# A mixture-of-experts kernel: one-hots compared a set at a time in half precision, token products moved and split

### What does this kernel compute?

```python
def reference(x, ...):
    xn = layernorm(x)
    s = attn(xn, ...)                      # a chunked recurrence
    g = silu(ffn(xn, ...))
    return x + s * g

def ffn(flat, gate_W, w1_e, w3_e, w2_e, w1_s, w3_s, w2_s):
    probs = softmax(flat @ gate_W.T)
    top_v, top_i = top_k(probs, 2)
    gates = zeros((T, 8)).at[arange(T)[:, None], top_i].set(top_v)
    out_e = (silu(flat @ w1_e) * (flat @ w3_e)) @ w2_e      # 8 experts
    shared = mean over 8 of (silu(flat @ w1_s) * (flat @ w3_s)) @ w2_s
    return 0.5 * shared + 0.5 * sum(gates * out_e)
```

### Which lines change?

The lane and block numbers are kept in half precision, each written twice side by side, so that the comparison of a whole set of eight runs over pairs. Lane sets are all built on VectorE, one half later than the block set. The token products come one half later, four of a set on ScalarE (ahead of the high part) and four on VectorE. From half 12 to 43 the low parts alternate, even halves on GpSimd and odd ones on VectorE.

```diff
-        block_f, lane_f = [take([P, NT, 2]) for i in range(2)]
+        block16, lane16 = [take([P, SETS, LANES, 2], F16) for i in range(2)]
+        count16 = take([P, NBLK], F16)
...
-        POOL_LOWS = 2 * FIRST - 4
+        def low_on_pool(i):
+            return i < LOWS_FIRST or (i < 2 * FIRST - 4 and i % 2 == 0)
+        LOWS_FIRST = 12
...
                 # GpSimd
             for i in range(2 * FIRST):
-                if i < POOL_LOWS:
+                if low_on_pool(i):
                     pool_first_low(i)
-                for n in pool_lanes(i):
-                    pool_lane(n)
...
                 # ScalarE
             def act_tokens(m):
                 A.wait_ge(sem["hot_block"], m + 1)
-                for k in range(2):
-                    half = hot_block[:, m % BLOCK_SETS, k * LANES // 2:(k + 1) * LANES // 2, :]
-                    A.mul(half, half, C("token")[:, 16 * k + m:16 * k + m + 1]).then_inc(sem["hot_token"], 1)
+                half = hot_block[:, m % BLOCK_SETS, 0:FOUR, :]
+                A.mul(half, half, C("token")[:, m:m + 1]).then_inc(sem["hot_token_a"], 1)
...
+                    for m in block_sets(2 * v + h - 1):
+                        act_tokens(m)
                     act_split(v, h)
-                    for m in block_sets(2 * v + h):
-                        act_tokens(m)
...
                 # VectorE
-                V.tensor_copy(lane_f[:, :, :], lane_i[:, :, :]).then_inc(sem["lanes"], 1)
-                V.tensor_copy(block_f[:, :, :], block_i[:, :, :]).then_inc(sem["blocks"], 1)
+                for a, b, name in ((block16, block_i, "blocks"), (lane16, lane_i, "lanes")):
+                    for d in range(2):
+                        V.tensor_copy(a[:, :, :, d].rearrange("p t (k g) -> p t k g", k=2),
+                                      b.rearrange("p (g t) k -> p t k g", t=SETS)).then_inc(sem[name], 1)
...
-                V.tensor_tensor(hot_block[:, m % BLOCK_SETS, :, :].rearrange("p (k g) b -> p k g b", k=2),
-                                C("count")[:, 0:NBLK].unsqueeze(1).unsqueeze(1).to_broadcast([P, 2, LANES // 2, NBLK]),
-                                by_set(block_f, m).unsqueeze(3).to_broadcast([P, 2, LANES // 2, NBLK]),
+                V.tensor_tensor(hot_block[:, m % BLOCK_SETS, :, :].rearrange("p j (a b) -> p j a b", b=2),
+                                pair(count16[:, 0:NBLK]).unsqueeze(1).to_broadcast([P, LANES, NBLK // 2, 2]),
+                                block16[:, m, :, :].unsqueeze(2).to_broadcast([P, LANES, NBLK // 2, 2]),
                                 ALU.is_equal).then_inc(sem["hot_block"], 1)
...
+            def dve_tokens(m):
+                V.wait_ge(sem["hot_block"], m + 1)
+                half = hot_block[:, m % BLOCK_SETS, FOUR:LANES, :]
+                V.tensor_scalar(half, half, C("token")[:, 16 + m:17 + m], None, ALU.mult).then_inc(sem["hot_token_v"], 1)
...
+                    for m in block_sets(i - 1):
+                        dve_lane_set(m)
+                        dve_tokens(m)
                     for m in block_sets(i):
                         dve_block_set(m)
-                    for m in lane_sets(i):
-                        dve_lane_set(m)
-                    if i >= POOL_LOWS:
+                    if not low_on_pool(i):
                         dve_split(v, h)
```

More of the change, by code:

```diff
@@ L185, in build @@
         NBLK = ROUTED * TPU
+        SETS, LANES, LANE_SETS, BLOCK_SETS = 16, 2 * NT // 16, 4, 3
+        FOUR = LANES // 2
         take = carve(*[t[:, :, :].rearrange("p a b -> p (a b)").bitcast(F32) for t in (sxh, sxl)])
         block_i, lane_i = [take([P, NT, 2]).bitcast(I32) for i in range(2)]
-        block_f, lane_f = [take([P, NT, 2]) for i in range(2)]
+        block16, lane16 = [take([P, SETS, LANES, 2], F16) for i in range(2)]
+        count16 = take([P, NBLK], F16)
         pos = take([P, NT, 2]).bitcast(I32)
@@ L198, in build @@
         late = carve(rows[:, :, :].rearrange("p a b -> p (a b)"))
-        SETS, LANES, LANE_SETS, BLOCK_SETS = 16, 2 * NT // 16, 4, 3
         hot_lane = late([P, LANE_SETS, LANES, P], F16)
@@ L340, in slot_of, with set_half, pair, lows @@
             return next(i for i in range(HOT_SLOTS) if n in hots(i))
[L342 to L346, removed]
+        def set_half(m):
+            return HOT_FIRST + slot_of(LANES * m)
         def block_sets(i):
[L349 to L363, removed]
+            return [m for m in range(SETS) if set_half(m) == i]
+        def pair(a):
+            return a.rearrange("p (a b) -> p a b", b=2)
+        def low_on_pool(i):
+            return i < LOWS_FIRST or (i < 2 * FIRST - 4 and i % 2 == 0)
+        def lows(i, on_pool):
+            return sum(low_on_pool(j) == on_pool for j in range(i + 1))
+        LOWS_FIRST = 12
         ROUTE_CHOSEN = 12
@@ L386, in low_done @@
         def low_done(engine, i):
-            if i < POOL_LOWS:
-                engine.wait_ge(sem["gu_lo_first"], i + 1)
+            if low_on_pool(i):
+                engine.wait_ge(sem["gu_lo_first"], lows(i, True))
             else:
-                engine.wait_ge(sem["gu_lo"], i - POOL_LOWS + 1)
+                engine.wait_ge(sem["gu_lo"], lows(i, False))
         @block.sync
@@ L569, in pool_first_low @@
                 G.tensor_tensor(gul[:, v % 2, s], gu[:, i % 2, :], guh[:, v % 2, s], ALU.subtract).then_inc(sem["gu_lo_first"], 1)
[L571 to L580, removed]
             def pool_sorted(r):
@@ L860, in dve_prologue @@
                 V.tensor_copy(not_before[:, :], C("not_before")).then_inc(sem["tri"], 1)
+                V.tensor_copy(count16[:, :], C("count")[:, 0:NBLK]).then_inc(sem["counts16"], 1)
                 V.memset(ones16[:, :], 1.0).then_inc(sem["tri"], 1)
@@ L1006, in dve_lanes @@
                 V.wait_ge(sem["lane_step"], 2)
-                V.tensor_copy(lane_f[:, :, :], lane_i[:, :, :]).then_inc(sem["lanes"], 1)
-                V.tensor_copy(block_f[:, :, :], block_i[:, :, :]).then_inc(sem["blocks"], 1)
+                for a, b, name in ((block16, block_i, "blocks"), (lane16, lane_i, "lanes")):
+                    for d in range(2):
+                        V.tensor_copy(a[:, :, :, d].rearrange("p t (k g) -> p t k g", k=2),
+                                      b.rearrange("p (g t) k -> p t k g", t=SETS)).then_inc(sem[name], 1)
             def dve_block_set(m):
                 if m == 0:
-                    V.wait_ge(sem["blocks"], 1)
+                    V.wait_ge(sem["blocks"], 2)
+                    V.wait_ge(sem["counts16"], 1)
                 if m >= BLOCK_SETS:
                     V.wait_ge(sem["hot_used"], LANES * (m - BLOCK_SETS + 1))
-                V.tensor_tensor(hot_block[:, m % BLOCK_SETS, :, :].rearrange("p (k g) b -> p k g b", k=2),
-                                C("count")[:, 0:NBLK].unsqueeze(1).unsqueeze(1).to_broadcast([P, 2, LANES // 2, NBLK]),
-                                by_set(block_f, m).unsqueeze(3).to_broadcast([P, 2, LANES // 2, NBLK]),
+                V.tensor_tensor(hot_block[:, m % BLOCK_SETS, :, :].rearrange("p j (a b) -> p j a b", b=2),
+                                pair(count16[:, 0:NBLK]).unsqueeze(1).to_broadcast([P, LANES, NBLK // 2, 2]),
+                                block16[:, m, :, :].unsqueeze(2).to_broadcast([P, LANES, NBLK // 2, 2]),
                                 ALU.is_equal).then_inc(sem["hot_block"], 1)
@@ L1021, in dve_lane_set @@
                 if m == 0:
-                    V.wait_ge(sem["lanes"], 1)
+                    V.wait_ge(sem["lanes"], 2)
                 if m >= LANE_SETS:
                     V.wait_ge(sem["hot_used"], LANES * (m - LANE_SETS + 1))
-                V.tensor_tensor(hot_lane[:, m % LANE_SETS, :, :].rearrange("p (k g) l -> p k g l", k=2),
-                                C("count")[:, 0:P].unsqueeze(1).unsqueeze(1).to_broadcast([P, 2, LANES // 2, P]),
-                                by_set(lane_f, m).unsqueeze(3).to_broadcast([P, 2, LANES // 2, P]),
+                V.tensor_tensor(hot_lane[:, m % LANE_SETS, :, :].rearrange("p j (a b) -> p j a b", b=2),
+                                pair(count16[:, 0:P]).unsqueeze(1).to_broadcast([P, LANES, P // 2, 2]),
+                                lane16[:, m, :, :].unsqueeze(2).to_broadcast([P, LANES, P // 2, 2]),
                                 ALU.is_equal).then_inc(sem["hot_set"], 1)
+            def dve_tokens(m):
+                V.wait_ge(sem["hot_block"], m + 1)
+                half = hot_block[:, m % BLOCK_SETS, FOUR:LANES, :]
+                V.tensor_scalar(half, half, C("token")[:, 16 + m:17 + m], None, ALU.mult).then_inc(sem["hot_token_v"], 1)
             def dve_source():
@@ L1349, in pe_hot @@
                 m, k, g = hot_of(n)
[L1350 to L1354, removed]
+                T.wait_ge(sem["hot_set"], m + 1)
+                T.wait_ge(sem["hot_token_v" if k else "hot_token_a"], m + 1)
```

(1 more changed line is left out.)

### What did one profiled run look like?

The page is one execution under the profiler, slowest core; times in us unless marked ns, Lnnn a source line. Parts: engine busy times, 40 slices in busy tenths (PEclk is TensorE's granted clock), DMA queues, the critical chain, the costliest instruction groups (busy, mean ns, idle before and its releaser), DMA issues.

```text
span 910.5 us, 25877 instructions
## 1 busy us (share of the span) xinstructions
PE 731.5 (80%) x9696; PEld 583.0 (64%) x9696; DVE 587.3 (64%) x1214; ACT 483.9 (53%) x1016; POOL 505.1 (55%) x541
## 2 busy tenths in 40 slices
PE   3777776768797789887888887888887879999993
PEld 2565655657576677665766666766766757667662
DVE  7999657665455565545455545555554669999994
ACT  6755666664454455544555445454554655455550
POOL 2435764665556656546464555454545446566663
PEclk9999998899997899989999999898998999999996
DMA  9821112101111122232222222322223376677741
GB/s 248 221 69 36 35 49 47 36 7 41 39 36 39 49 78 77 83 103 82 76 75 79 74 81 79 108 85 65 81 75 72 93 219 186 190 216 210 228 143 48
DMA packets 106040, 87.82 MB, mean 96 GB/s; under 512 B 20610, under 2 KB 90884, under 8 KB 105924
## 3 DMA queue, kind: packets, MB, share of 16 engines
q1 hardware_dynamic: 96836, 66.96, 24.7%
q0 software_dynamic: 9088, 19.21, 8.1%
HBM read 51.40 MB, written 34.73 MB: 95 GB/s over the span
## 4 chain that ended last, share of the span: by engine, by line
DVE 33%; PE 23%; issue 16%; ACT 15%; another core or an unknown queue 9%; DMA 1%; POOL 1%; SPq 0%; ACTq 0%; DVEq 0%; POOLq 0%
DVE hidden L1108 10%; DVE wwords L1195 5%; DVE hidden L1211 5%; ACT hidden L714 5%; PE banks L1407 4%; PE banks L1409 4%; PE banks L1408 4%; DVE rows L1015 3%; ACT hidden L719 3%; ACT rows L760 2%; PE banks L1445 2%; ACT ybuf L741 2%; PE banks L1424 2%; PE banks L1425 2%
## 5 line engine op out<-in xcount | busy, mean ns | idle before, releaser
L1108 DVE TENSOR_TENSOR hidden<-hidden,banks 128x512 f32<-128x512 f32 x206 | 140.8, 684 | 203.5 <-ACT hidden L714 173.0
L591 POOL DMA_INDIRECT srows<-normed_rows,source x142 | 145.9, 1028 | 129.9 <-DVE picked_gate L1089 81.6
L719 ACT CAST hidden<-hidden 128x512 f16<-128x512 f32 x206 | 127.3, 618 | 153.4 <-DVE hidden L1108 139.5
L600 POOL DMA_INDIRECT expert_rows<-ybuf,dest x142 | 143.5, 1011 | 114.6 <-ACT ybuf L741 83.6
L1407 PE MATMUL banks<-sxh,wwords 128*128 128x256 f16 x568 | 163.8, 288 | 30.8 <-issue 22.1
L1409 PE MATMUL banks<-sxh,wwords 128*128 128x256 f16 x568 | 163.7, 288 | 15.8 <-issue 15.8
L1408 PE MATMUL banks<-sxl,wwords 128*128 128x256 f16 x568 | 163.6, 288 | 11.2 <-issue 11.2
L1424 PE MATMUL banks<-wwords,hidden 128*128 (+1 forms) x824 | 154.2, 226 | 19.5 <-POOL hidden L569 13.1
L1114 DVE TENSOR_TENSOR hidden<-hidden 128x512 f16<-128x512 f32 x162 | 112.2, 692 | 77.0 <-ACT hidden L719 48.6
L1426 PE MATMUL banks<-wwords,hidden 128*128 (+1 forms) x824 | 151.8, 225 | 7.7 <-issue 7.5
L1425 PE MATMUL banks<-wwords,hidden 128*128 (+1 forms) x824 | 152.6, 226 | 4.4 <-issue 4.4
(11 more groups left out here) (187 smaller groups left out, 1627.8 us busy)
## 6 DMA issues: line engine op xcount, KB each, us to landing
rows<-x SPq DMA_DIRECT2D x32, 256.0 KB, 4.6
rows<-expert_rows SPq DMA_DIRECT2D x32, 256.0 KB, 3.4
normed_rows<-rows SPq DMA_DIRECT2D x16, 256.0 KB, 4.9
r_rows<-rows SPq DMA_DIRECT2D x32, 128.0 KB
rd_rows<-rows SPq DMA_DIRECT2D x32, 128.0 KB
stage<-r_rows SPq DMA_DIRECT2D x16, 256.0 KB, 4.7
k_rows<-rows SPq DMA_DIRECT2D x32, 128.0 KB
kd_rows<-rows SPq DMA_DIRECT2D x32, 128.0 KB
```

Of the source, the lines that this page charges most:

```text
L591: G.indirect_dma_start(srows[:, r % NXB, t, :], None, rows_in, bass.IndirectOffsetOnAxis(source[:, r * TPU + t:r * TPU + t + 1], 0)).then_ ...
L600: G.indirect_dma_start(rows_out, bass.IndirectOffsetOnAxis(dest[:, r * TPU + t:r * TPU + t + 1], 0), ybuf[:, r % NYB, t, :], None).then_in ...
L719: A.copy(guh[:, v % 2, h * 2 * UNIT:(h + 1) * 2 * UNIT], gu[:, i % 2, :]).then_inc(sem["gu_hi"], 1)
L1108: V.tensor_tensor(gu[:, i % 2, :], sg[:, i % 2, :], psum[2 * (i % 2) + 1][:, :], ALU.mult).then_inc(sem["gated"], 1)
```

### How fast was the old version?

| what | before |
|---|---|
| median of 3 runs | 916.8 us (912.78 to 917.81) |
| profiled execution, its own time | 912.31 us |
| its span | 910.5 us |
| mean granted TensorE clock | 0.941 |
| busy share PE / DVE / ACT / POOL | 80% / 64% / 53% / 55% |
| busy tenths from 68 to 205 us, PE | 7 7 7 6 7 6 |
| the same slices, DVE | 9 6 5 7 6 6 |
| the same slices, ACT | 5 6 6 6 6 4 |
| the same slices, POOL | 5 7 6 4 5 6 |

### What was predicted before the run?

A VectorE-ScalarE loop was taken to bound halves 13 to 43, then TensorE and the usual latencies at 3.2 us a half. Saving 30 x 0.49 = 15 us gave 902 us, range 891 to 911.

### Did it help?

Run time went down by 3.8%.

| what | before | after |
|---|---|---|
| median of 10 runs each | 916.61 us (912.66 to 920.31) | 880.62 us (878.22 to 884.32) |
| ratio, 95% interval | | 0.9619 [0.9592, 0.9646] |
| profiled execution, its own time | 912.31 us | 879.09 us |
| its span | 910.5 us | 877.3 us |
| gates of halves 12 to 43, first start to last start | 112.9 us, 31 intervals of 3.64 us | 77.7 us, 31 intervals of 2.51 us |

The kernel is 36 us faster. The gates, one per half, place the gain: the first of the stretch starts 0.7 us later than before, the last 34.5 us earlier, and the distance holds to the end (33.8 us at the sort's last step, 33.5 at the recurrence, 33.2 in the span). So, in the profiled executions, the stretch has all of it.

The account below looks back on a forecast made before the run.

Parts of the forecast that it names:

- A loop between VectorE and ScalarE set the pace: Halves 13 to 43: no engine full; ScalarE waits for VectorE's block compare, VectorE's gate for ScalarE's SiLU; 3.69 us a half.
- 28 compares of 25.0 + 15.7 us become 32 of about 22 us: VectorE, halves 13 to 43: compares take half the time each; token products (about 5 us) and 15 low halves are added.
- The new limit lies near the pace of the routed halves: Halves 13 to 43 should fall from 3.69 to 3.2 us each, near the 3.27 us mean over 151.8 to 416.5 us.
- TensorE's work becomes the limit: Halves 13 to 43: TensorE's work stays, so it and the usual latencies should set the pace, 3.2 us a half.
- GpSimd's relief shortens the waits of the down-projections: Halves 13 to 43: GpSimd loses lane compares and half its lows (1.44 us each under contention); down-projections wait less.
- If the half-precision compares keep their old length: Other side: VectorE carries some 20 us more ahead of the gates, stretch about 115 us, kernel 921 us; chance of slower 0.05.
- Everything behind the stretch moves by as much: After halves 13 to 43 all follows in order, so the kernel's end moves by the 15 us saved.

### Why was the prediction too small?

The prediction was 902 us, 15 us faster, within 891 to 911; the kernel took 880.62 us, 36 us faster. The side and the place were right, the size was not.

The main cause of the gain: in the 31 intervals between halves 12 and 43, ScalarE hardly waits any more (2.9 us in all, before 21.0) for a block set that VectorE is still comparing before it goes on to the SiLU that VectorE's gate needs, and the compares themselves are little more than half as long. The stretch fell from 112.9 to 77.7 us. Put on one after the other, the parts measured: token products one half later, 17.4 us (112.9 to 95.5); compares in half precision, 13.5 us (to 82.0); lane sets and half of the low halves moved from GpSimd to VectorE and the products split, 4.3 us (to 77.7), a last step that the times don't tell from chance (ratio to before 0.9664 without it, 0.9619 with it, and the intervals overlap). Taken out of the whole change, the first part (with the split) cost 24.0 us and the second 18.3, more than they gave when added. With long compares in the whole change VectorE is busy 91.7 of 95.5 us, for it has the lane sets and low halves of GpSimd besides. Two things were not taken apart: whether the short compares act through VectorE's own order or through GpSimd, whose busy time fell by 14.1 us when they were added; and how much TensorE's higher granted clock gave (0.92 in the stretch before, 1.00 after), though in the kernel after 7.4 us less of TensorE's work took only 1 us off the stretch.

- *A loop between VectorE and ScalarE set the pace, and the block compare and the token products held 43% of it.* Right. With the products put back behind the fresh compare in the whole change, the stretch went from 77.7 to 101.7 us.
- *28 compares of 25.0 + 15.7 us become 32 of about 22 us; VectorE's total hardly changes.* Right: 12.8 + 12.0 = 24.8 us, and VectorE was busy 71.4 us in the stretch before and 69.2 after. The 16 token products took 7.5 us where about 5 were put down. The compare of a block set fell from a median of 1334 to 742 ns. The Trainium skill, page "VectorE: DVE Perf Modes", section "The perf-mode tier table", gives a 16-bit `tensor_tensor` in SBUF twice the rate of a 32-bit one; the trace comes near it, 1.8 times here, with the row's number stored twice and read in pairs.
- *The new limit lies near the pace of the routed halves, 3.2 us a half.* This step failed, and it is the whole error: 30 x 0.49 us were counted, and the measured interval fell by 3.64 - 2.51 = 1.13 us, 31 times. The routed halves were taken as what TensorE and the latencies allow, since they have as many matmuls. But TensorE was busy only 426 of 510 us among them (84%), so their pace was no limit of TensorE's; what sets it wasn't tested, and it bounds nothing here. Two better figures stood in the trace before. Its shared halves ahead of the stretch, without the sort's matmuls, ran at 2.84 us each (13 gates of VectorE from 48.1 to 82.2 us). And TensorE's 79.4 us busy in the stretch, over 31 intervals, is 2.6 us a half; even that is no floor, for the same work took 69.8 us, 2.25 us a half, in the kernel after, at a granted clock of 1.00 in place of 0.92.
- *TensorE's work becomes the limit.* Wrong as well. With four of twelve up-projection matmuls of each half left out TensorE was busy 7.4 us less, and the stretch lost only 1 us. What sets the 2.51 us isn't settled: VectorE is busy 69.2 of 77.9 us and holds most of the chain, but with the low halves taken off it the stretch didn't shorten (79.3 us). VectorE was then still busy 65.9 of 78.4 us, not 10 us less: among others its token products took 810 ns at the median instead of 360. An experiment with less work on VectorE and none more on GpSimd was not made.
- *GpSimd's relief shortens the waits of the down-projections.* True in the trace (10.3 us of TensorE's waits in the stretch before, none listed after), but worth little: with the low halves back on GpSimd the ratio to before was 0.9658 [0.9581, 0.9734], against 0.9619 [0.9592, 0.9646]. With the lane sets left there too, and only the products later and the compares short, the waits were 9.1 us and the stretch still 30.9 of the 35.2 us shorter.
- *If the half-precision compares keep their old length, 921 us.* Priced wrong too: with single-precision compares in the otherwise complete change the kernel took 890.07 us where the kernel before took 906.05 on the same chip (ratio 0.984 [0.9763, 0.9918]). The extra work came as forecast, VectorE busy 91.7 us where it was 71.4; the forecast left out that most of VectorE's waits for ScalarE's SiLU go in that case as well (4.0 us, before 40.1).
- *Everything behind the stretch moves by as much.* Right: 34.5 us at the last gate of the stretch, 33.2 at the end of the profiled execution.

### What carries over to other kernels?

Where no engine is full, look for an in-order engine that waits for something fresh before work that another loop needs: letting the consumer lag by one step cost two moved lines here and gave half of the gain. When that loop is opened, look for the next limit in the busy times of the same stretch, not in the pace of another stretch with the same matmuls; that one may have waits of its own. And undo parts from the whole as well as adding them to the start, for the parts here gave 17.4 and 13.5 us added, but 24.0 (with the split) and 18.3 undone.

### What did the runs show of the hardware?

VectorE and GpSimd hold each other up in this kernel. The timeline of the kernel after (start us, us) shows a block compare that starts while GpSimd subtracts, and one that starts when GpSimd is idle:

```profile
125.16 1.17 POOL L565 TENSOR_TENSOR hidden<-hidden 128x512 f16<-128x512 f32 x1 [6.52 <-ACT hidden L702]
125.23 1.70 DVE L1001 TENSOR_TENSOR rows<-sxl,sxh 128x1136 f16<-128x1136 f16 x1
...
132.27 0.74 DVE L1001 TENSOR_TENSOR rows<-sxl,sxh 128x1136 f16<-128x1136 f16 x1
```

The first takes 0.96 us more, and ends 0.60 us after GpSimd does; it looks like a wait for the whole of GpSimd's instruction rather than a slower rate. The token products of the kernel after last 0.36 us at the median and up to 1.27. The other way round, in the whole change with single-precision compares, GpSimd's subtraction grew from 1.16 us to as much as 2.15 where it started during a compare of VectorE's. The Trainium skill, page "SBUF — State Buffer", section "Who interferes with whom", says that a VectorE instruction with two SBUF inputs, or in a two-port mode, and a GpSimd instruction that reads SBUF exclude each other for a whole instruction, whichever came second waiting; these rows agree. It would explain why short compares on VectorE also shorten GpSimd's work (1493 to 1301 ns a low half); no run isolates it.

TensorE's granted clock was 0.92 in the mean of the stretch before and 1.00 in the stretch after; its waits for the gate fell from 21.5 to 5.0 us in the same step. The 0.92 is a mix of the two levels: in the kernel before TensorE ran no matmul from 87 to 89 us, the granted clock then read 0.50 (1.2 GHz) from 90 to 92 us, with TensorE busy throughout, and 1.00 (2.4 GHz) from 93. In the kernel after TensorE ran none from 120 to 122 us either, and there the clock stayed at 1.00. Nearly the same matmul records (837 and 855) were busy 79.4 us before and 69.8 after. So a TensorE busy time that is read at a granted clock under 1.00 is too long as a floor.
